# K of the second cross-attention kept in SBUF cells; a second place for weights and turned weights in the last seven pairs

### What does this kernel compute?

```python
x = x + _L0_xattn_ref(...); x = x + _L0_attn_ref(...); x = x + _L0_ffn_ref(...)
x = x + _L1_xattn_ref(_layernorm(x), ctx_2048, Wq, Wkv, null_kv, Wout, ln_scale, ln_bias)
x = x + _L1_attn_ref(...); x = x + _L1_ffn_ref(...)

def _L1_xattn_ref(x, context, ...):          # HEADS, DH = 16, 64
    q = split_heads(x @ Wq) * DH ** -0.5
    k, v = split(context @ Wkv, 2)           # 8 x 1601 x 1024 each
    k = concatenate((null_kv[0], k)); v = concatenate((null_kv[1], v))
    attn = softmax(einsum('bhid,bhjd->bhij', q, k))
    out = einsum('bhij,bhjd->bhid', attn, v) @ Wout
    ...
```

### What was edited?

K stays in SBUF (`store`, 32 cells of a quarter chunk for four pairs' worth of places) and goes to HBM no more; the next batch's results go into the cells of pairs that have been scored, so the writing of a cell waits on `scored`. To make room there is one place for values and one for turned weights, eight slots for split operands for nine, one buffer of sums for two. A pair follows K by 8 steps (9 before). The first raw chunk lies in `x`'s place, loaded before the stage; `x` is saved to HBM and comes back at the end of the K work. From pair 57 on a second place for weights and turned weights lies where raw chunks and slots were, and a pair's attention comes two steps after its scores. The orders of ACT's, DVE's and PE's work in a step, and of ACT's and DVE's in the stage of quads of V, are changed.

```diff
@@ queries, sync
+            sp.dma_start(io.x_kept, x[:, :, :]).then_inc(x_saved, 16)
             vw.sp(sp, PAIRS)
             quads.begin_sp(sp)
+            sp.wait_ge(x_saved, 16)
+            sp.dma_start(first_raw, io.ctx_k[0, 0, 0, :, :]).then_inc(ld_first, 16)
@@ QuadWork, dve
             self.add(dve, i, 0)
-            if step and not later:
-                keys.low_given(dve, s)
-            elif step:
+            self.add(dve, i, 1)
+            if step and later:
                 keys.low(dve, s, 3)
                 keys.low(dve, s, 4)
                 keys.second(dve, s)
-            self.add(dve, i, 1)
...
@@ KeyWork
-    SLOTS = 9
-    STAGED = 3
+    SLOTS = 8
+    def cell(self, b, p, q):
+        if b == 0:
+            return KQ * p + q
+        return self.cell(b - 1, 2 * q + p // GP, p % GP)
+    def keys_of(self, b, p, q):
+        n = self.cell(b, p, q)
+        return self.store[(slice(None),) + tuple(n >> k & 1 for k in (4, 3, 2, 1, 0))]
     def out_place(self, i, k, l):
-        return self.staged[(4 * i + k) % self.STAGED][:, :, l, 0:self.wide(i)]
+        t, g = self.OUTS[k]
+        return self.cells(i // KQ, g, i % KQ)[:, :, :, t, l, 0:self.keys_in(i, k)]
     def out_high(self, act, i, k):
         act.wait_ge(self.added, 14 * i + self.OUT_ADDED[k])
-        n = 4 * i + k
-        if n >= self.STAGED:
-            act.wait_ge(self.k_out[n % self.STAGED], 16 * (n // self.STAGED))
+        b, q = divmod(i, KQ)
+        if b:
+            act.wait_ge(self.scored, 2 * ((b - 1) * PAIRS + 2 * q + self.OUTS[k][1] + 1))
-    def out(self, sp, i, k):
...
-        sp.dma_start(self.kd[i // KQ, i % KQ, t, g * GP:(g + 1) * GP, :, :].rearrange("c p n -> p c n"),
-                     self.staged[n % self.STAGED].rearrange("p c l n -> p c (l n)")).then_inc(self.k_out[n % self.STAGED], 16)
@@ attend
-        BEHIND = 2 * KQ + 1
+        BEHIND = 2 * KQ
+        TAIL = NF - PAIRS + 1
+        def turn_place(f):
+            return int(f >= TAIL and f % 2)
+        def before(f):
+            return f - 1 if f < TAIL else f - 2 if f > TAIL else None
@@ attend, sync
-            def load_keys(f):
...
             def load_values(f):
-                if f >= 2:
-                    sp.wait_ge(av_done, 2 * (f - 1))
+                if f:
+                    sp.wait_ge(av_done, 2 * f)
...
+                if 1 <= f < TAIL:
+                    load_values(f)
                 if f >= 0:
                     turn(f, 0)
                     turn(f, 1)
+                if f > TAIL:
+                    load_values(f - 1)
+            load_values(NF - 1)
@@ attend, tensor
             for t in range(STEPS + 1):
                 f = t - BEHIND
+                if t < PARTS:
+                    for n in range(3):
+                        kw.pe(pe, 7 * t + n)
                 if 0 <= f < NF:
                     score(f)
                 if t < PARTS:
-                    for n in range(3):
-                        kw.pe(pe, 7 * t + n)
-                if f >= 1:
+                    kw.pe(pe, 7 * t + 3)
+                    kw.pe(pe, 7 * t + 4)
+                if 1 <= f < TAIL:
                     attend_to(f - 1)
+                elif f > TAIL:
+                    attend_to(f - 2)
                 if t < PARTS:
-                    for n in range(3, 7):
-                        kw.pe(pe, 7 * t + n)
+                    kw.pe(pe, 7 * t + 5)
+                    kw.pe(pe, 7 * t + 6)
+            attend_to(NF - 1)
@@ attend, vector: in the loop
-                if 0 <= f < NF:
-                    peak_of(f)
-                if quad and later:
+                if quad and not later:
+                    kw.add(dve, i, 0, 0)
+                    kw.low(dve, i + 1, 0)
+                elif quad:
                     kw.add(dve, i, 2, 1)
                     kw.add(dve, i, 3, 0)
                     kw.add(dve, i, 4, 0)
+                    kw.low(dve, i + 1, 3)
+                    kw.out_low(dve, i, 0)
+                    kw.add(dve, i, 3, 1)
+                    kw.add(dve, i, 4, 1)
+                if pair:
+                    peak_of(f)
...
```

More of the change, by code:

```diff
@@ L724, in act @@
             self.keep(act, i)
+            for r in nxt[0:3]:
+                self.high(act, i + 1, r)
+            if step and later:
+                keys.high(act, s, 3)
+                keys.high(act, s, 4)
+            self.out_high(act, i, 0)
+            for r in nxt[3:5]:
+                self.high(act, i + 1, r)
+            self.out_high(act, i, 1)
             if step and not later:
@@ L727, in act @@
             elif step:
[L728 to L733, removed]
-                keys.high(act, s, 5)
[L735 to L739, removed]
+                keys.high(act, s, 5)
             for r in nxt[5:7]:
@@ L742, in act @@
             self.out_high(act, i, 2)
+            if step and later:
+                keys.high(act, s, 6)
             self.out_high(act, i, 3)
@@ L759, in dve @@
                 keys.second(dve, s)
-            self.add(dve, i, 1)
             self.add(dve, i, 2)
             self.out_low(dve, i, 0)
-            if step and later:
-                keys.low(dve, s, 5)
-                keys.fourth(dve, s)
             if more:
@@ L770, in dve @@
             self.out_low(dve, i, 1)
-            if step and later:
-                keys.low(dve, s, 6)
+            if step and not later:
+                keys.low_given(dve, s)
+            elif step:
+                keys.low(dve, s, 5)
+                keys.fourth(dve, s)
             if more:
@@ L776, in dve @@
             self.out_low(dve, i, 2)
+            if step and later:
+                keys.low(dve, s, 6)
             self.add(dve, i, 6)
@@ L1755, with __init__ @@
     OVER_OUT = {0: 4, 1: 3, 3: 2}
-    def __init__(self, nc, io, st, kd, tk, rest, banks):
-        self.nc, self.io, self.kd, self.tk, self.banks = nc, io, kd, tk, banks
+    def __init__(self, nc, io, st, tk, rest, first_raw, ld_first, scored, banks):
+        self.nc, self.io, self.tk, self.banks, self.scored = nc, io, tk, banks, scored
         carve = Carve(rest)
[L1760 to L1764, removed]
+        self.raws = [first_raw.rearrange("p (h n) -> p h n", h=2), carve.take([P, 2, self.WIDE])]
+        self.slots = [carve.take([P, 2, self.WIDE], f16) for s in range(self.SLOTS)]
+        later = Carve(rest[:, 2 * CC * KN:])
+        self.parts_later = later.take([P, 2, JT * P], f16)
+        self.turned_later = later.take([P, 2, JT, P], f16)
+        self.spare = carve.take([P, 2, P], f16)
+        self.sum = st.sb("sum", [P, self.WIDE])
@@ L1765, in __init__ @@
         self.held = st.sb("held", [P, 4, self.HALF, KN])
+        store = st.sb("store", [P, 4 * PAIRS * 4 * KN], f16)
+        self.store = store[:, :].rearrange("p (a b c d e t l n) -> p a b c d e t l n", a=2, b=2, c=2, d=2, e=2, t=2, l=2)
         self.s_made, self.op_hi, self.op_lo, self.s_lo, self.prod, self.copied, self.added, self.out_hi, self.out_lo, \
-            self.out_clear = st.sems("s_made op_hi op_lo s_lo prod copied added out_hi out_lo out_clear")
-        self.ld = [st.sem(f"ld_raw{t}") for t in range(2)]
@@ L1769, in __init__ @@
-        self.k_out = [st.sem(f"k_landed{s}") for s in range(self.STAGED)]
+            self.null_in = st.sems("s_made op_hi op_lo s_lo prod copied added out_hi out_lo null_in")
+        self.ld = [ld_first, st.sem("ld_raw1")]
+    def cell(self, b, p, q):
[5 more added lines that the diff above has]
+        return self.store[(slice(None),) + tuple(n >> k & 1 for k in (4, 3, 2, 1, 0))]
@@ L1771, in wide, with cells @@
+    def cells(self, b, g, q):
+        first, by_one, by_two = [self.cell(b, g * GP + j, q) for j in (0, 1, 2)]
+        one, two = (by_one - first).bit_length() - 1, (by_two - first).bit_length() - 1
+        v = self.store[(slice(None),) + tuple(slice(None) if k in (one, two) else first >> k & 1 for k in (4, 3, 2, 1, 0))]
+        return v if two > one else v.rearrange("p a b t l n -> p b a t l n")
     def wide(self, i):
@@ L1780, in load @@
         for t in range(2):
[L1781 to L1786, removed]
+            if i or t:
+                sp.dma_start(self.raws[t].rearrange("p h n -> p (h n)"),
+                             self.io.ctx_k[i // KQ, i % KQ, t, :, :]).then_inc(self.ld[t], 16)
     def slot(self, i, r):
@@ L1820, in sums_second @@
             return
+        a = self.raws[0]
         g.wait_ge(self.s_lo, 4 * i + 2)
@@ L1823, in sums_second @@
         g.wait_ge(self.s_lo, 4 * i + 3)
-        g.tensor_tensor(self.sums[:, 0, :], self.raws[0][:, 1, :], self.sums[:, 1, :], ALU.subtract)\
-            .then_inc(self.s_made, 1)
+        g.wait_ge(self.op_lo, 3 * i + 2)
+        g.tensor_tensor(a[:, 1, :], a[:, 1, :], a[:, 0, :], ALU.subtract).then_inc(self.s_made, 1)
+        g.wait_ge(self.s_made, 4 * i + 4)
         self.low_of_sum(g, i, 5)
@@ L1919, in out_low @@
             .then_inc(self.out_lo, 1)
-    def out(self, sp, i, k):
```

(180 more changed lines are left out.)

60 lines of the change are left out of this document (19 added, 41 removed).

### What did one profiled run look like?

One profiled execution on the slowest core, in us unless ns is written; L12 is line 12 of the kernel. 1 busy time (PEld: TensorE's weight loads), 2 busy tenths in 40 slices (PEclk: granted clock), 3 DMA queues, 4 the chain that ended last, 5 costly groups with the idle time before them and its releaser, 6 DMA issues. The chain is left out here.

```text
span 3156.2 us, 52755 instructions
## 1 busy us (share of the span) xinstructions
PE 2806.2 (89%) x21569; PEld 1830.7 (58%) x21569; DVE 1997.1 (63%) x2464; ACT 1198.2 (38%) x1853; POOL 775.1 (25%) x597
## 2 busy tenths in 40 slices
PE   6999999988989988879999999999999974696799
PEld 3334444433444433358889988889889962334453
DVE  5359999994645776655566766666666653458410
ACT  3354434323423333333344444444444432164210
POOL 1000000000002544454544444444444410010000
PEclk9999999999999999989999999999999986797899
DMA  5133343343324333333599999999999989201203
GB/s 200 48 108 94 89 142 94 98 130 120 121 74 130 101 111 114 103 99 112 152 213 228 212 218 219 226 224 224 232 220 223 223 187 205 91 1 27 107 7 140
DMA packets 614472, 447.07 MB, mean 142 GB/s; under 512 B 252404, under 2 KB 584501, under 8 KB 610007
## 3 DMA queue, kind: packets, MB, share of 16 engines
q1 hardware_dynamic: 614230, 443.69, 53.3%
HBM read 281.78 MB, written 107.32 MB: 123 GB/s over the span
## 5 line engine op out<-in xcount | busy, mean ns | idle before, releaser
L1873 PE MATMUL ca_p_k<-early_region,early_r 128*128 128x201 f16 (+1 forms) x1376 | 346.6, 252 | 24.6 <-DVE early_region L1849 14.5
L1874 PE MATMUL ca_p_k<-early_region,early_r 128*128 128x201 f16 (+1 forms) x1376 | 343.9, 250 | 0.0
L1875 PE MATMUL ca_p_k<-early_region,early_r 128*128 128x201 f16 (+1 forms) x1376 | 343.8, 250 | 0.0
L1898 DVE TENSOR_TENSOR ca_held<-ca_p_k,ca_held 128x402 f32<-128x402 f32 (+1 forms) x448 | 241.3, 567 | 121.1 <-PE ca_p_k L1875 121.1
L390 PE MATMUL vw_pv<-vw_wv,vw_ctx 128*128 128x512 f16 (+1 forms) x688 | 263.7, 383 | 35.7 <-PEq L74 15.1
L1873 PE MATMUL ca_p_k<-early_region 128*128 128x201 f16 (+1 forms) x1024 | 257.7, 252 | 22.9 <-DVE ca_held L1898 22.9
L392 PE MATMUL vw_pv<-vw_wv,vw_ctx 128*128 128x512 f16 (+1 forms) x688 | 263.2, 383 | 0.0
L391 PE MATMUL vw_pv<-vw_wv,vw_ctx 128*128 128x512 f16 (+1 forms) x688 | 263.1, 382 | 0.0
L1874 PE MATMUL ca_p_k<-early_region 128*128 128x201 f16 (+1 forms) x1024 | 255.5, 250 | 0.0
L1875 PE MATMUL ca_p_k<-early_region 128*128 128x201 f16 (+1 forms) x1024 | 255.5, 250 | 0.0
L601 POOL TENSOR_TENSOR cq_sums<-vw_ring 128x512 f32<-128x512 f32 x9 | 13.3, 1479 | 780.1 <-DMA vw_ring<-in_ctx_t 778.8
(11 more groups left out here) (578 smaller groups left out, 7403.0 us busy)
## 6 DMA issues: line engine op xcount, KB each, us to landing
early_region<-in_ctx_k SPq DMA_DIRECT2D x64, 804.0 KB, 8.7
kd<-ca_k_out SPq DMA_DIRECT2D x128, 402.0 KB, 5.8
vd<-vw_vst SPq DMA_DIRECT2D x192, 256.0 KB, 2.3
ca_vals<-vd SPq DMA_DIRECT2D x64, 768.0 KB
vw_ring<-in_ctx_t SPq DMA_DIRECT2D x89, 512.0 KB, 3.8
ca_keys<-kd SPq DMA_DIRECT2D x64, 703.5 KB, 6.2
ex_w_d<-in_w_d SPq DMA_DIRECT2D x8, 2048.0 KB, 7.2
vw_ring<-in_w_kv SPq DMA_DIRECT2D x16, 512.0 KB, 4.2
```

The costliest lines, as they stand in the source:

```text
L1873: self.nc.tensor.matmul(o[:, e, :], w[:, 0, c, f], x[:, 0, k], start=(c == 0), stop=False)
L1874: self.nc.tensor.matmul(o[:, e, :], w[:, 0, c, f], x[:, 1, k], start=False, stop=False)
L1875: last = self.nc.tensor.matmul(o[:, e, :], w[:, 1, c, f], x[:, 0, k], start=False, stop=(c == self.HALF - 1))
L1898: self.nc.vector.tensor_tensor(self.part(out, h, w), self.bank(m), self.part(other, h, w), ALU.add)\
```

### What were the times without the change?

| | |
|---|---|
| median of 3 runs | 3164.3 us (3164.27 to 3166.12) |
| profiled execution, its span | 3157.9 us, 3156.2 us |
| PE busy, share of the span | 2806.2 us, 89% |
| DVE busy | 1997.1 us, 63% |
| ACT busy | 1198.2 us, 38% |
| POOL busy | 775.1 us, 25% |
| DMA, mean over the span | 142 GB/s |
| K to HBM, 128 transfers of 402 KB | 5.8 us to landing |
| keys from HBM, 64 of 703.5 KB and 64 of 98.5 KB | 6.2 and 7.3 us to landing |

### What was predicted before the run?

TensorE was taken to set the loop's pace, busy 193 of 200 us at full clock. Terms: 20 - 3 + 11 + 10 - 6 + 6 = 38 us faster, giving 3126 us, range 3100 to 3148.

### Faster or slower?

The edit saved 1.8% of the run time.

| | before | after |
|---|---|---|
| median (of 4 runs each) | 3164.28 us | 3106.2 us |
| lowest to highest | 3161.32 to 3166.12 | 3102.17 to 3110.01 |
| ratio, 95% interval | | 0.9817, 0.980 to 0.9834 |
| profiled span | 3156.2 us | 3108.1 us |

What follows compares the result with a forecast made beforehand.

Steps and rivals of the forecast that it cites:

- The terms before the last: Loop and tail: 20 us of bank waits, less 3, plus 11 for K, plus 10 for pair distances, less 6.
- The last term: Before the loop: earlier loading of the first chunk and the order in the quads of V give some 6 us.
- 20 of the 37 us of bank waits in the loop go, less 3 for one more pair: Loop: TensorE's 37.0 us waiting for banks DVE has not added up falls by 20; one more pair inside costs 3.
- the new order lets DVE wait less on ACT: Loop: adds put ahead of the softmax let DVE wait less on ACT between them, the ground for the 20 us.
- K of the last batch needn't go out and back: 11 us: Behind the loop: the 13.8 us wait for keys goes, less some 3 us until the last part is split.
- The last pairs 9.6 us apart for 11.1, 10 us won; the end 6 us longer: Last eight pairs: two places win 7 x 1.5 = 10 us; one place for values makes the 14.7 us end longer.
- The transfers of K that go away free little in the loop: Loop: TensorE sets the pace, so dropped transfers free little by themselves, although DMA engines are at 0.97.
- The way to the other side: Loop: single values place and SyncE queue cost 1.2 us per step, 67 us, about 3215 us; slower 0.05.

### Why was the prediction right in sum and wrong in its terms?

It said 3126 us in a range of 3100 to 3148, and 3106.2 came out: the direction and the range hold, but by luck. The terms before the last, 32 us in the forecast, made it some 1 us slower in the two profiles: 6.6 us lost in the K work, 5.2 us won behind it. The last term, 6 us in the forecast, gave 55.9 us. The main cause of the measured gain stands in that last term, "earlier loading and the order in the quads of V: some 6 us". (Earlier loading was worth 4.8 us: from the last add of a quad to the first matmul of K it was 11.9 us before and 7.1 after, and 7.1 as well with the old order in the quads and all else of the change.)

- **The order in the quads of V, priced at a part of 6 us, was worth 48 us and is the main cause.** With that order alone put into the kernel before, it took 3109.25 us for 3157.25; with all the rest of the change and the old order, 3151.67. And of the order only one move shows a gain: with nothing but the first three splits of a newly loaded chunk of K's weights (on ACT, and their low parts on DVE) moved behind the second output of the even quads the kernel took 3112.2 us; with only the odd quads' order changed, 3156.13, no difference. In the kernel before, ACT came to those splits about when their load was issued and stood for 39.8 us in seven waits; the splits of V's operands behind it in ACT's order, whose data were there, stood too, and DVE and TensorE after them. TensorE stood for 33 us more than after and was busy 18 us longer with the same matmuls, some of them at the lower clock: after a stand of 4.87 us the matmuls of 512 columns started 0.43 us apart for 0.215, at a granted clock of 0.50 (1.2 GHz of 2.4).
- The Trainium skill, "PSUM — Partial Sum Buffer", section "Engine vs sequencer instructions", says that the queues of ScalarE, VectorE and GpSimd are strictly first in, first out. The trace agrees: ACT's split of V's operands, ready all along, started 0.9 us after the first of the splits ahead of it, which had waited 6.16 us for its load.
- The Trainium skill, "TensorE: Matmul & The Clock Gate", section "Wait — 56ns, not 53.3ns?", gives 426.7 ns from start to start at 512 columns while the array is cold and 215.7 ns warm. The trace agrees, with 0.43 and 0.215 us.
- **How it was missed.** The prediction gave no row for its 6 us and asked of no wait in the quads what stood behind it. In the trace of before, the list of waits of that stage has 30.4 us for TensorE's matmuls, and the row that names the cause, ACT's 39.8 us for a DMA in seven waits, is in the same list. The 18 us of longer matmuls are in no wait at all: they show in the mean granted clock of the stage, 0.95 for 1.00 after, and in the busy time of the same 1429 matmuls.
- **"20 of the 37 us of bank waits in the loop go, less 3 for one more pair": wrong in sign.** The waits grew to 44.0 us, and the K work got 6.6 us longer. The new order did take DVE's adds ahead of the softmax, but it also put a split that waits for GpSimd's third sum ahead of the scaling of the weights on ACT, and DVE's low part of the weights and the adds behind it came late, about once in each quad that runs beside pairs. With that one split put back behind the scaling, the kernel after took 3058.58 us, the waits for banks fell to 1.9 us, and TensorE was busy for 200 of 200 us in a stretch of the loop. So the step "the new order lets DVE wait less on ACT" failed by that one split: in one even step of the kernel after DVE waited 4.46 us on ACT for the weights. What the adds ahead of the softmax save by themselves no run shows.
- **"K of the last batch needn't go out and back: 11 us": right.** TensorE's wait of 13.8 us for these keys is gone, and it waits 2.9 us in its place for the last write to the cells. From the last matmul of K to the first reduction of the last eight pairs it was 20.5 us before and 6.2 after, 14.3 won (that stretch of before also held part of one pair more).
- **"The last pairs 9.6 us apart for 11.1, 10 us won; the end 6 us longer": mis-sized.** They lay 10.6 us apart, 3.9 us won, and the end was 13.1 us longer. The first three distances were 8.2 to 9.0 us, under the 9.6 that were hoped for; then TensorE waited for values (41.7 us in all), since their one place can be filled only when the attention before has ended, behind two transposes on the same queue. With a second place for values too, all distances were 8.2 to 9.0 us and the kernel took 3083.59 us. The prediction charged the single place to the end alone and not to each pair.
- **"The transfers of K that go away free little in the loop": not settled.** The DMA share fell from 0.97 to 0.54 there, and with all of the change but the order in the quads the kernel gained only 5.6 us; but that is a net of the late split's loss. With the split put back the K work took 1143.5 us, for 1186.9 in the kernel before, and no run tells what the missing transfers and what the new order in the loop gave of that.
- **The way to the other side** (1.2 us of waiting in each of 56 steps for values or a cell) didn't come: in the loop no wait of TensorE for either shows in the trace of after.

### What carries over to other kernels?

In an engine's program order, work that waits for a load just issued should stand behind work whose data are there: here three such splits at the head of every second quad cost 45 of 3157 us, through two more engines and the clock. Before pricing a reordering, follow each wait of the limiting engine back to its first cause, and compare busy times of the same matmuls for what the clock takes; here a pure reordering was worth more than the large change that it came with, and another one, in the loop, took some 46 us from it. When one buffer of a chain is doubled, see which single one is next: the turned weights had two places, and the values set the pace.

### What was not expected of the hardware?

- A DMA share of 0.97 went with 193 busy us of 200 on TensorE, one of 0.54 with 191 under the new order, and one of 0.57 with 200 once a single split on ACT was moved: with half the DMA share TensorE still stood, for a split on ACT. Whether the full queues had a part in the 7 us of before, no run shows.
- Six stands of 3.46 to 5.06 us, 26.1 us in all, were each followed within 1 us by matmuls at a granted clock of 0.50, and the same 1429 matmuls were busy 18 us longer than in the kernel without these stands; the list of waits shows nothing of the 18.
